# A mixer and a mixture of experts on one core: one sum in memory that begins as x2, gb gathered with each slot's rows, and the output copied from the sum

## The edit

The multiplication by gb moves into the experts. The sum begins as x2 itself, so neither 1/gb nor x2g is computed. A row of h2_d grows from 544 to 1056 elements, the last 512 of which are gb of the row's batch, copied there from memory to memory during the mixer; a gather brings them with the row. VectorE multiplies each slot's yo by them. There is one sum acc_d; at the first slot of an expert the scatter waits until the three before it have landed (a bit for each slot, packed in tab_w, says where), else until the one four slots back has. Row buffers xg and yo are eight each. The last part is gone: the sum is copied to the output from memory to memory in four copies of 1 MB.

```diff
-TOK = HID + EXP
+TOK = HID + EXP + HID
...
-                        sp.wait_ge(s_x2g, c)
-                        sp.dma_start(acc_d[0][(c - 1) * P:c * P, :], x2g[:, :]).then_inc(s_sx, 16)
+                        sp.wait_ge(s_x2b, c)
+                        sp.dma_start(acc_d[(c - 1) * P:c * P, :], x2[:, :]).then_inc(s_sx, 16)
...
+                    if n > 0 and s == 6 and n // STEPS < BATCH:
+                        b = n // STEPS
+                        sp.dma_start(h2_d[b * SEQ:(b + 1) * SEQ, HID + EXP:],
+                                     mod_d[b:b + 1, 5 * HID:6 * HID].broadcast_to([SEQ, HID])).then_inc(s_gb, 16)
...
-                    nc.gpsimd.tensor_tensor(x2g[:, :], x2[:, :], rg_b[:, :], ALU.mult).then_inc(s_x2g, 1)
...
-                    sp.dma_start(acc_d[1].rearrange("(n p) d -> p n d", p=P),
-                                 zero[:, 0:HID].rearrange("p (o d) -> p o d", o=1)
-                                 .broadcast_to([P, NT + 1, HID])).then_inc(zeroed, 16)
...
+                    link(nc.vector.memset(fresh[:, 0:1], 0.0))
+                    link(nc.vector.tensor_tensor(fresh[:, 1:], bank[3][0:1, 1:COLS], eid[:, 0:COLS - 1], ALU.not_equal))
+                    link(nc.vector.scalar_tensor_tensor(out=packed[:, :], in0=of_group(fresh, 1), scalar=float(EXP),
+                                                        in1=of_group(fresh, 0), op0=ALU.mult, op1=ALU.add))
...
+                    link(nc.vector.tensor_scalar(tab_w[:, :], packed[:, :], 16.0, None, ALU.mult))
...
+                    for i in range(2):
+                        most = sp.value_load(tab_s[0:1, i:i + 1], min_val=16, max_val=16 * GROUPS)
+                        for k in range(2 * i, 2 * i + 2):
+                            sp.wait_ge(scattered[k], most)
+                            sp.sem_inc(landed, 1)
                     for b in range(BATCH):
-                        sp.dma_start(gb[:, b, :], mod_d[b:b + 1, 5 * HID:6 * HID].broadcast_to([P, HID])).then_inc(c_gb, 16)
+                        sp.dma_start(out[b], acc_d[b * SEQ:(b + 1) * SEQ, :]).then_inc(c_out, 16)
+                    sp.wait_ge(c_out, 16 * BATCH)
...
-                    def add_rows(s):
-                        if s >= 2:
-                            pool.wait_ge(scattered[s % 2], 16 * (s // 2))
+                    def add_rows(s, fresh):
+                        if s >= FLY:
+                            pool.wait_ge(scattered[s % FLY], 16 * (s // FLY))
                             pool.sem_inc(may_write, 1)
-                        pool.wait_ge(y_read, s + 1)
-                        pool.indirect_dma_start(acc_d[s % 2], rows(s), yo[s % 4][:, :], None,
-                                                compute_op=ALU.add).then_inc(scattered[s % 2], 16)
+                        for back in range(1, min(s, FLY - 1) + 1):
+                            k, n = (s - back) % FLY, (s - back) // FLY
+                            if n:
+                                pool.wait_ge(scattered[k], fresh + 16 * n)
+                            else:
+                                pool.wait_ge(scattered[k], 16)
+                            pool.sem_inc(may_add, 1)
+                        pool.wait_ge(yo_made, s + 1)
+                        pool.indirect_dma_start(acc_d, rows(s), yo[s % OUTS][:, :], None,
+                                                compute_op=ALU.add).then_inc(scattered[s % FLY], 16)
...
-                            pool.wait_ge(w_set, i + 1)
-                            pool.wait_ge(x_turned, i + 1)
-                            gather(i + 4)
+                            if i >= LAG:
+                                pool.wait_ge(w_set, i - LAG + 1)
+                                pool.wait_ge(x_turned, i - LAG + 1)
+                                pool.wait_ge(yo_made, i - LAG + 1)
+                                gather(i - LAG + SEEN)
...
+                                dve.wait_ge(y_read, s + 1)
+                                dve.wait_ge(gathered[s % SEEN], 16 * (s // SEEN + 1))
+                                nc.vector.tensor_tensor(yo[s % OUTS][:, :], yo[s % OUTS][:, :], xg[s % SEEN][:, HID + EXP:],
+                                                        ALU.mult).then_inc(yo_made, 1)
...
-                        sp.dma_start(ya[b][:, :, :], rows(acc_d[0], b)).then_inc(c_y[b], 16)
...
-                        act.dma_start(yb[b][:, :, :], rows(acc_d[1], b)).then_inc(c_y[b], 16)
...
-                            nc.vector.tensor_tensor(half(ya, b, i), half(ya, b, i), half(yb, b, i), ALU.add).then_inc(c_sum, 1)
...
-                            nc.vector.tensor_tensor(half(ya, b, i), half(ya, b, i),
-                                                    gb[:, b:b + 1, :].broadcast_to([P, 2, HID]), ALU.mult).then_inc(c_done, 1)
```

More of the change, by code:

```diff
@@ L31 @@
 UNROLL = 4
+SEEN = 8
+OUTS = 8
+FLY = 4
 GROUPS = SLOTS // UNROLL + 1
@@ L224, in mixer @@
         x2 = sb("x2", [P, HID])
-        rg_b = sb("rg_b", [P, HID])
-        x2g = sb("x2g", [P, HID])
         h2 = sb("h2", [P, HID])
@@ L278, in mixer @@
         s_rows = sem("s_rows")
+        s_gb = sem("s_gb")
         s_modT = sem("s_modT")
@@ L318, in mixer @@
         s_x2b = sem("s_x2b")
-        s_x2g = sem("s_x2g")
         s_sx = sem("s_sx")
@@ L369, in mod_load @@
                 def mod_load(b):
-                    for j, dst in ((2, ga_b), (4, cb_b), (3, sb_b), (6, rg_b)):
+                    for j, dst in ((2, ga_b), (4, cb_b), (3, sb_b)):
                         sp.dma_start(dst[:, :], mod_d[b:b + 1, j * HID:(j + 1) * HID].broadcast_to([P, HID])) \
@@ L426, in _ @@
                             sp.dma_start(mod_d[:, j * HID:(j + 1) * HID], tile[rows, :]).then_inc(s_rows, 16)
-                        sp.dma_start(mod_d[:, 6 * HID:], x2[mod_at[5][0], :]).then_inc(s_rows, 16)
                     if n == 5:
-                        sp.wait_ge(s_rows, 80)
+                        sp.wait_ge(s_rows, 64)
                         mod_load(0)
                         residual(0)
+                    if n > 0 and s == 6 and n // STEPS < BATCH:
+                        b = n // STEPS
+                        sp.dma_start(h2_d[b * SEQ:(b + 1) * SEQ, HID + EXP:],
+                                     mod_d[b:b + 1, 5 * HID:6 * HID].broadcast_to([SEQ, HID])).then_inc(s_gb, 16)
                     if s == 1 and 0 <= u + 2 < UNITS:
@@ L460, in _ @@
                                 mod_load(c // NQ)
+                sp.wait_ge(s_gb, 16 * BATCH)
                 sp.wait_ge(s_sx, 16 * CHUNKS)
@@ L873, in norm2 @@
                     nc.gpsimd.tensor_tensor(rs2[:, :], rs2[:, :], mhalf[:, 0:1], ALU.pow).then_inc(s_rs2, 1)
[L874 to L877, removed]
-                    nc.gpsimd.tensor_tensor(x2g[:, :], x2[:, :], rg_b[:, :], ALU.mult).then_inc(s_x2g, 1)
                     pool.wait_ge(s_xn2, c + 1)
-                    pool.wait_ge(s_bc, 64 * (c // NQ + 1))
+                    pool.wait_ge(s_bc, 48 * (c // NQ + 1))
                     link(nc.gpsimd.tensor_tensor(h2[:, :], h2[:, :], cb_b[:, :], ALU.mult))
@@ L951, in mod_row @@
                                                               op1=ALU.mult)
-                        link(last)
                         if j == 5:
-                            nc.vector.reciprocal(sgn, row).then_inc(s_row, 1)
+                            last.then_inc(s_row, 1)
+                        else:
+                            link(last)
                 def stats(u, q):
@@ L1163, in residual_sum @@
                     dve.wait_ge(s_rms, c + 1)
-                    dve.wait_ge(s_bc, 64 * (c // NQ + 1))
+                    dve.wait_ge(s_bc, 48 * (c // NQ + 1))
                     if c:
@@ L1222, in build @@
     x, cT, wmod, w_in, w_out, convp, vecs, mup, nw, dcol, gwT, wexp, bexp = ins
-    mod_d = nc.dram_tensor("mod_d", [BATCH, 7 * HID], F32, kind="Internal").ap()
+    mod_d = nc.dram_tensor("mod_d", [BATCH, 6 * HID], F32, kind="Internal").ap()
     cum_d = nc.dram_tensor("cum_d", [UNITS, HEADS, 3, UT], BF16, kind="Internal").ap()
     h2_d = nc.dram_tensor("h2_d", [(NT + 1) * P, TOK], F32, kind="Internal").ap()
-    acc_d = [nc.dram_tensor(f"acc_d{i}", [(NT + 1) * P, HID], F32, kind="Internal").ap() for i in range(2)]
+    acc_d = nc.dram_tensor("acc_d", [(NT + 1) * P, HID], F32, kind="Internal").ap()
     with ExitStack() as whole:
@@ L1242, in build, with experts @@
               mod_d, cum_d, acc_d, h2_d, bank, ident, upto, ones, tv, ti)
-        experts(nc, wexp, bexp, mod_d, h2_d, acc_d, out, bank, ident, upto, ones, tv, ti)
-def experts(nc, wexp, bexp, mod_d, h2_d, acc_d, out, bank, ident, upto, ones, tv, ti):
+        experts(nc, wexp, bexp, h2_d, acc_d, out, bank, ident, upto, ones, tv, ti)
+def experts(nc, wexp, bexp, h2_d, acc_d, out, bank, ident, upto, ones, tv, ti):
     TK = NT * TOPK
@@ L1259, in experts @@
         tab_u = sb("tab_u", [1, GROUPS], I32)
-        tab_s = sb("tab_s", [1, 1], I32)
+        tab_s = sb("tab_s", [1, 2], I32)
```

(104 more changed lines are left out.)

## What the kernel has to compute

```python
gb = (2 * (gb >= 0) - 1) * jnp.maximum(jnp.abs(gb), 0.25)
...
x = x + ga * _L0_attn_ref(h, ...)              # x2 in the kernel
h = _layernorm(x, axis=-1) * (1 + cb) + sb
x = x + gb * _L0_ffn_ref(h, ...)

# _L0_ffn_ref
logits = x @ gate_w.T + gate_b
topk_logits, topk_idx = jax.lax.top_k(logits, K)          # K = 4 of 32
topk_weight = jax.nn.softmax(topk_logits, axis=-1)
...
activated = (up + 1.0) * glu
outs = jax.lax.ragged_dot(activated, w_down, group_sizes) + b_down[gid]
y = jnp.sum(outs * topk_weight[..., None], axis=1)
```

## Baseline

| what | before |
|---|---|
| median of the runs | 1370.24 us |
| the profiled execution | 1368.04 us, span 1366.3 us |
| PE busy | 1182.3 us (87%) |
| VectorE (DVE) busy | 869.8 us (64%) |
| ScalarE (ACT) busy | 618.4 us (45%) |
| GpSimd (POOL) busy | 466.0 us (34%) |
| granted TensorE clock, mean | 0.929 |
| moved by DMA | 204.12 MB, mean 149 GB/s |

### Its profile

The page is one execution under the profiler, slowest core; times in us unless marked ns, Lnnn a source line. Parts: engine busy times, 40 slices in busy tenths (PEclk is TensorE's granted clock), DMA queues, the critical chain, the costliest instruction groups (busy, mean ns, idle before and its releaser), DMA issues. The chain is left out here.

```text
span 1366.3 us, 21082 instructions
## 1 busy us (share of the span) xinstructions
PE 1182.3 (87%) x6583; PEld 715.7 (52%) x6583; DVE 869.8 (64%) x1629; ACT 618.4 (45%) x1329; POOL 466.0 (34%) x424
## 2 busy tenths in 40 slices
PE   5869998989989899999897447999999999999960
PEld 3636665666656656666554234445444444444430
DVE  3768778698687986978866483444444444444435
ACT  1566766757668576685665122222222222222210
POOL 4120341333323323142243222444444444444430
PEclk8979999999999999999997657999999999999985
DMA  6623322342224322342210267968897998755549
GB/s 210 223 67 102 80 86 70 106 117 63 80 76 122 90 69 86 87 111 64 79 42 33 85 238 295 325 143 242 258 354 218 314 292 235 182 96 95 91 80 368
DMA packets 101380, 204.12 MB, mean 149 GB/s; under 512 B 17517, under 2 KB 56703, under 8 KB 96275
## 3 DMA queue, kind: packets, MB, share of 16 engines
q1 hardware_dynamic: 77240, 148.07, 32.3%
q0 software_dynamic: 18848, 46.02, 16.0%
q10 hardware_dynamic: 5179, 8.61, 1.7%
HBM read 162.50 MB, written 40.17 MB: 148 GB/s over the span
## 5 line engine op out<-in xcount | busy, mean ns | idle before, releaser
L1664 PE MATMUL bank<-wr,xT 128*128 x672 | 303.0, 594 | 0.2 <-issue 0.2
L526 PE MATMUL bank<-hT,wring 128*128 128x256 f32 x1152 | 279.4, 394 | 8.3 <-ACT cv L706 5.7
L526 PEld LDWEIGHTS bank<-hT,wring 128*128 128x128 f32 x1152 | 219.6, 197 | 47.6 <-issue 11.1
L1622 POOL DMA_INDIRECT acc_d<-yo,idx x82 | 130.2, 1588 | 242.1 <-DVE yo L1753 242.1
L1664 PEld LDWEIGHTS bank<-wr,xT 128*128 128x128 f32 x672 | 127.8, 191 | 160.3 <-issue 160.3
L1731 DVE TENSOR_TENSOR gu<-bank,br 128x512 f32<-128x512 f32 x84 | 58.1, 692 | 219.8 <-PE bank L1664 219.8
L759 ACT ACTIVATE M<-bank 128x512 f32<-128x512 f32 x256 | 139.1, 600 | 102.3 <-PE bank L486 102.2
L1713 ACT ACTIVATE at<-bank 128x256 f32<-128x256 f32 x83 | 31.9, 384 | 338.3 <-PE bank L1671 338.3
L1183 DVE TENSOR_TENSOR M<-M,cbm 128x1024 f32<-128x1024 f32 x128 | 167.3, 1307 | 26.0 <-ACT M L764 24.8
L1680 PE MATMUL bank<-wr,at 128*128 x328 | 154.3, 593 | 0.0
L764 ACT ACTIVATE M<-M 128x512 f32<-128x512 f32 x256 | 148.3, 640 | 0.0
(11 more groups left out here) (244 smaller groups left out, 1647.0 us busy)
## 6 DMA issues: line engine op xcount, KB each, us to landing
wr<-in_wexp SPq DMA_DIRECT2D x32, 1536.0 KB, 9.3
wring<-in_w_in SPq DMA_DIRECT2D x72, 512.0 KB, 4.3
br<-in_bexp SPq DMA_DIRECT2D x32, 512.0 KB, 11.0
acc_d<-zero SPq DMA_DIRECT2D x1, 4352.0 KB, 13.6
x_in<-in_x SPq DMA_DIRECT2D x8, 512.0 KB, 4.0
x<-in_x SPq DMA_DIRECT2D x16, 256.0 KB, 3.1
acc_d<-x2g SPq DMA_DIRECT2D x16, 256.0 KB, 4.6
h_d<-h SPq DMA_DIRECT2D x16, 256.0 KB, 2.7
```

The lines of the kernel that those rows point to most:

```text
L526: last = nc.tensor.matmul(t[:, side * UT:(side + 1) * UT], w[:, k, side * P:(side + 1) * P], hT[:, k, :], start=(k == 0), stop=(k == KH - 1))
L1622: pool.indirect_dma_start(acc_d[s % 2], rows(s), yo[s % 4][:, :], None, compute_op=ALU.add).then_inc(scattered[s % 2], 16)
L1664: product = nc.tensor.matmul(GUB[c][:, :], xT[c][:, k * P:(k + 1) * P], part(wr, rings[u + LAG], k * 2 * FF, 2 * FF), start=(k == 0), stop ...
```

## Timing with the edit

Run time went up by 0.63%.

| | before | after |
|---|---|---|
| median of the runs | 1369.92 us | 1378.91 us |
| ratio, 95% interval | | 1.0063 [1.0045, 1.008] |
| span of the profiled execution | 1366.3 us | 1378.7 us |
| PE busy | 1182.3 us | 1191.9 us |
| moved by DMA | 204.12 MB | 217.83 MB |

The account below looks back on a forecast made before the run. TensorE was taken to set the pace in the expert part, its period unchanged, with the gain at the end: 1370.2 - 17 + 0.8 + 1.5 + 1.5 - 2, or 1355 us, between 1343 and 1366.

Parts of the forecast that it names:

- The step that failed: Expert part: a scatter's wait at a change of expert holds only GpSimd, eight buffers decouple TensorE; no change of TensorE's period.
- The strongest way to the other side: Expert part: 21 MB more gathered rows saturate DMA, TensorE stalls 0.7 us in 82 slots, about 1400 us; over 2% slower: 0.06.
- The end: After the experts: 35 us of loading, adding and storing two sums give way to a copy of 18 us, removing 17 us.
- the last multiply's 0.8 us: Last slot of the expert part: the added multiply by gb delays the end by 0.8 us.
- The term that was mis-sized: End of the kernel: copying 4.2 MB takes some 15 us at the loads' rate, taken as 18 us for same-memory copying.
- Before the experts: Routing: seven more small linked operations on VectorE ahead of idx, about 0.2 us each, +1.5 us.
- From idx to the first product: Start of the experts: first gathers bring rows of 4.2 KB in place of 2.2 KB, +1.5 us before TensorE starts.
- The mixer with sixteen fewer GpSimd multiplies: Mixer: GpSimd loses sixteen multiplies, TensorE is over 90% busy there, so 2 us off, mostly at its end.
- The multiply on VectorE: Expert part: the added multiply by gb, 0.69 to 0.75 us a slot, fits in VectorE's idle 2.53 us.

## Afterwards

### Why the prediction was wrong

The forecast was 1355 us (1343 to 1366); measured were 1378.91 us.

**The main cause.** At every change of expert GpSimd waits until the scatters before have landed. From 985 to 1185 us, while weights are loaded, a landing takes 8.4 us in the median and up to 14.9 us, against TensorE's period of 5.81 us a slot, and the gathers behind stand in the same in-order program. Within an expert the scatters follow 3.2 us apart when their rows are ready, but these short steps do not make up for the long ones: from 984.5 to 1195.8 us the changed kernel made 31 steps from scatter to scatter, 6.8 us each, 1.0 us too slow, 31 us in all. TensorE then had no rows (22.4 us of waits for gathers, 0.2 before). With the two alternating sums and their waits two slots back put in again, the second sum left out of the output and everything else kept, the kernel took 1346.83 us (ratio to the kernel before 0.9855 [0.9838, 0.9873], against 1.0063 [1.0045, 1.008] of the change): the waits of the one sum cost 28 us. In its profiled execution 33.7 of the 37.4 us by which the expert part had grown are gone; what the other 3.7 us consist of was not taken apart. With the waits kept and the scatters going to two tensors in turn it took 1378.54 us, so it is the waits and not the target.

**The step that failed** was "A wait for the scatter before at a change of expert therefore holds only GpSimd, which eight buffers on either side decouple from TensorE". The sum therefore had nothing for a slower expert part, which took 37.4 us more. Two errors made the step. First, it took 5.3 us, the median landing over the whole expert part, as inside the period. In the kernel before, scatters took 8.7 us in the median and 11.1 us at most from 985 to 1185 us, and 4.9 us in the median afterwards; the wait two slots back, 11.6 us, covered that, a wait one slot back does not. Second, buffers absorb a delay but not a rate. Up to 985 us they did what the forecast said, and TensorE was busy for 150.00 of 150 us; the first wait for a gather ended at 998 us. More slack, with each scatter issued two slots later (the last two slots are not scattered in that run), gave back 11 to 14 us and left 17 us.

**The strongest way to the other side** was named as 21 MB more of gathered rows that saturate the DMA engines, at 1400 us. Its own terms give more: 0.7 us in each of 82 slots is 57 us, which on top of 1355 us makes 1412 us. Its sign and its symptom (late gathers) were right, its cause only in part. With two sums the wider rows cost 4 us (1346.83 us with them, 1343.72 us with rows without gb), hardly more than the uncertainty, although the DMA engines were 0.98 busy. With the one sum they cost 21 us (1356.95 us with rows without gb), and there a scatter landed in 8.4 us in the median with the wide rows and in 6.5 us with narrow ones. Without the weight loads beyond the eighth expert (the later ones use the weights that are held), but with the waits and the wide rows, the kernel took 1347.75 us in one execution and scatters landed in 5.0 us: the landing is long because of those loads. The Trainium skill's page "DMA: Bandwidth & Descriptors", section "Queues, rings and completion order", says that each DMA engine goes round between the queues that have work, a packet at a time. A scatter that lands in 5.0 us without the loads and in 8.4 us beside them agrees with that, though no run here shows the order of packets.

**The end** was forecast 17 us shorter; the last multiply's 0.8 us lies ahead of the last scatter's issue and so in the expert part. From that issue on it was 22.9 us shorter. The term that was mis-sized is the copy: 15.3 us from its issue to the end of the kernel, as the rate of the loads had given (some 15 us), not the 18 us that were taken for reading and writing the same memory. And 3.2 us were not in the forecast: from the last scatter's issue to the first load or copy of the sum it took 8.7 us before and 5.5 us after.

**Before the experts** the sizes of the routing part were right. Seven more small operations stand ahead of the slot table idx: from the first matmul of the routing to the end of idx it took 34.6 us before and 36.0 us after, +1.5 us as forecast. From idx to the first product it took 10.2 and 12.0 us, +1.9 us against 1.5 forecast. The mixer with sixteen fewer GpSimd multiplies ended 5.4 us earlier in the profile, at 785.1 us rather than 790.5 us, against 2 us forecast. In the profiled executions of the six other kernels, all without these multiplies, it ended between 781.3 and 787.1 us: always earlier than before, but by a size that one profile does not settle, and what part of it the multiplies have was not tried.

**The multiply on VectorE** was free, as forecast: in a late slot VectorE still waits 1.80 us for TensorE, 2.53 us before, and with two sums and narrow rows TensorE was busy for 200.00 of 200 us with the multiply kept.

The profile's sum is -5.4 (mixer) + 1.5 + 1.9 (routing and first product) + 37.4 (expert part) - 22.9 (end) = 12.5 us; the spans differ by 12.4 us.

### What to carry to other kernels

A wait that moves from two slots back to one slot back is priced by the landing time in the stretch where DMA is busiest, never by a median over stages, and against the period of the engine that it feeds. Where scatters and gathers are issued by one in-order engine, each wait of a scatter is also a wait of the next gather; buffers hide it only while its rate holds. Here the end without a second sum gave back 22.9 us, and the waits that the one sum needs cost 28 us, more than that. Whether a form with two sums and a copy at the end pays was not shown: the runs with two sums leave the second one out of the output, and adding it would cost time again.

### What the runs showed of the hardware

- A copy from memory to memory of 4.2 MB in four issues took 15.3 us from the first issue to the end of the kernel, 274 GB/s over that time. The loads of the two sums before took 24.5 us for 8.4 MB, or 342 GB/s, with stores beside them for part of it; at that rate 4.2 MB are an estimated 12.3 us, and the copy took 3.0 us more, start and landing included.
- A scatter with an add of 128 rows of 2 KB never landed in under 4.5 us from its issue in any run, of which 1.6 us are GpSimd's own instruction. Beside the weight loads it took up to 17.4 us (with the scatters issued two slots later). The Trainium skill's page "DMA: Bandwidth & Descriptors", section "Anatomy of one DMA — SWDGE (gpsimd) path", gives a fit of 2.0 us plus the bytes over 436 GB/s for one DMA; by it these 262 KB would take an estimated 2.6 us. The traces do not agree: they are higher even with GpSimd's 1.6 us added.
- A DMA share of 0.98 at 314 GB/s left TensorE fed (198.98 of 200 us busy), with two sums; a share of 0.88 with the waits did not (176.54 us). The share does not tell whether a stage is bound by DMA.
